# Attention pooling over 200 tokens on eight cores: other loads at the start, w2 spread on TensorE, and the last eight rows summed by matmuls

## The chip, the cores and the metric

The kernel runs on all eight NeuronCores of one Trainium2 chip. Each core computes 64 of the 512 rows and nothing passes between cores. The metric is the device time in microseconds of the slowest core. A run that is reported as T us holds somewhat more than the longest span in its profile.

Names used below: TensorE (PE) does matmuls and PEld is its weight load, VectorE is DVE, ScalarE is ACT, GpSimd is POOL, SyncE is SP. L-numbers are lines of the kernel's file.

## The reference

```
for each row b of 512, with x[b] of 200 x 128, cand[b] of 128, mask[b] of 200:
    h      = concat(x, cand, x * cand) @ W1 + b1          # 200 x 128, W1 is 384 x 128
    h      = where(h >= 0, h, a * h)
    scores = h @ W2 + b2                                   # 200
    w      = softmax(where(mask, scores, -inf))            # over 200 tokens
    out[b] = sum_t w[t] * x[t]                             # 128
```

Everything is float32.

## The kernel before, in words

The host gives x feature-major: 128 features on the partitions, then row and token. With W1 cut into W1a, W1b and W1c, the hidden layer of one row is one product: W_eff = W1a + cand * W1c (per row, 128 x 128) times x, plus a bias per row, bias = W1b^T cand + b1. Two rows make a pair (one bank of PSUM each), four rows a quad, two quads a group.

- **w_eff.** VectorE builds it row by row (`build_w`, L323) for eight quads, from a copy of w1a in a bank of PSUM (the first two rows from SBUF). GpSimd builds the other eight (L207, L211).
- **Hidden layer.** TensorE (`hidden_pair`, L449 to L463) multiplies into three banks in turn. ScalarE applies relu with the bias (L250) and frees the bank.
- **Scores.** Since where(h >= 0, h, a h) = a h + (1-a) relu(h), the score is a dot of x (`x_dots`, L483) plus a dot of relu (`relu_dots`, L493), both of the matmul kind with six-column weights, gathered in one bank. The weights of the x dots come from w1a, w1c, w2 and the candidates, on VectorE (L382, L360).
- **Softmax.** VectorE adds the mask and takes the maximum (`mask_and_max`, L335), ScalarE takes exponentials with their total (`exps_of`, L269), VectorE cuts the result into three bfloat16 parts (`cut`, L351 and L356).
- **Weighted sums.** TensorE spreads the weights of each row to all 128 partitions (`spread_weights`, L523), and VectorE multiplies with x and sums over tokens (`weighted_sums`, L343), one instruction for each row. Totals are spread with a matmul (L499), and one product with their reciprocal gives y, which SyncE stores.

The order on every engine is written out by hand. TensorE's main part is

```
for k in range(1, 6):
    hidden(2 * k + 1)
    hidden(2 * k + 2)
    spread_weights(k - 1)
    x_dots(k)
    relu_dots(k)
```

and around it stand a start (L536 to L550) and a tail (L557 to L574). Groups 0 to 6 hold eight rows each, groups 7 and 8 four; group 7's and 8's weights are spread whole in float32, and the last group uses other banks. Before the loop TensorE multiplies zeros: nine fills ahead of pair 0, three between pairs 0 and 1.

**Loads.** On SyncE's queue: first (w1c and candidates, 96 KB), then x in chunks of 2, 2, 4, 4, 4, 4 rows (100 KB a row), late masks (175 KB), and chunks of 8, 8, 8, 8, 8, 4. On ScalarE's queue: w1a (64 KB), second (w2 copied to every partition, and small fields, 74 KB), third (W1b, b1, row_at, 96.5 KB), early masks (50 KB). Each load has a semaphore of its own.

## Time and profile before

| | |
|---|---|
| median of 3 runs | 59.6 us (58.34 to 60.53) |
| the profiled execution | 58.75 us |
| its longest span (core 3 of 8) | 57.0 us |
| spans of the eight cores | 55.1 to 57.0 us |
| busy on core 3: PE, PEld, DVE, ACT, POOL | 49.3, 33.5, 40.0, 32.4, 21.5 us |

The page shows the slowest core. Its shares are averages over the whole span; what bounds a stage is read from the chain of waits and from windows over that stage. The ends of matmuls are modelled. A float32 matmul shows as two records. A wait for several semaphores is put down to the one that came last in the profile, so a wait for a load can carry an engine's name.

### The profile page before, as it was taken

The numbers are of one execution on the slowest core, as the hardware profiler recorded it, in microseconds if no ns is written. First come the engines' busy times: TensorE is split into PE (matmuls) and PEld (weight loads), VectorE is DVE, ScalarE is ACT, GpSimd is POOL, SyncE is SP. The second block draws the span as 40 slices with busy tenths as digits, with TensorE's granted clock in tenths as the row PEclk, the third lists the DMA queues.
The fourth block names the chain that finished last, engine by engine and source line by source line (L and its number), as shares of the span: only waits on it lengthen the run. The fifth ranks groups of instructions, "written<-read, shape, count | busy, mean of one in ns | idle before, by whom it ended". The sixth has DMA issues, their size and how long they took to land.

```text
span 57.0 us, 1409 instructions; the slowest of 8 cores (55.1 to 57.0 us)
## 1 busy us (share of the span) xinstructions
PE 49.3 (87%) x476; PEld 33.5 (59%) x476; DVE 40.0 (70%) x210; ACT 32.4 (57%) x100; POOL 21.5 (38%) x25
## 2 busy tenths in 40 slices
PE   0997899999999799999999999999979996778400
PEld 0331849676599359759957956965946563226200
DVE  2049899746079769587867947948976958659950
ACT  0190600599879907964992992996693755651000
POOL 6109739999901990393095089400000000000000
PEclk9999999999999999999999999999999999999975
DMA  0695899999999999994000000000000000000001
GB/s 0 167 142 93 254 278 271 342 292 325 340 328 306 351 356 344 308 321 183 25 12 0 0 0 0 0 0 12 0 0 0 0 0 6 0 0 0 12 0 23
DMA packets 2743, 7.25 MB, mean 127 GB/s; under 512 B 560, under 2 KB 1456, under 8 KB 2736
## 3 DMA queue, kind: packets, MB, share of 16 engines
q1 hardware_dynamic: 2160, 6.86, 39.1%
q10 hardware_dynamic: 576, 0.29, 3.1%
q8 instruction: 4, 0.07, 0.5%
q14 instruction: 3, 0.02, 0.1%
HBM read 7.12 MB, written 0.03 MB: 126 GB/s over the span
## 4 chain that ended last, share of the span: by engine, by line
PE 57%; DVE 29%; DMA 5%; issue 4%; ACT 1%; DVEq 0%
PE h_bank L461 34%; DVE product L343 12%; PE s_bank L483 9%; DVE w_eff L323 8%; PE s_bank L493 6%; DMA w1a<-w1a_in 5%; PE w_banks L523 4%; DVE neg_score L335 2%; DVE parts L356 2%; PE h_bank L534 2%; DVE less L351 2%; ACT exps L269 1%; PE w_banks L499 1%; DVE inv_total L421 1%; PE w_banks L542 1%
## 5 line engine op out<-in xcount | busy, mean ns | idle before, releaser
L461 PE MATMUL h_bank<-x,w_eff 128*128 128x200 f32 x128 | 26.7, 356 | 0.7 <-DVE w_eff L323 0.6
L461 PEld LDWEIGHTS h_bank<-x,w_eff 128*128 128x128 f32 x128 | 22.3, 198 | 5.4 <-issue 3.2
L250 ACT ACTIVATE relu<-h_bank,bias 128x200 f32<-128x200 f32 x64 | 22.2, 432 | 2.4 <-PE h_bank L461 2.4
L343 DVE CUSTOM_DVE_ANT_0 product<-w_banks,x 128x200 f32<-128x200 f32 x60 | 18.2, 361 | 4.5 <-PE w_banks L523 4.5
L207 POOL TENSOR_TENSOR w_eff<-first 128x512 f32<-128x512 f32 x8 | 8.3, 1042 | 8.7 <-DVE parts L356 4.6
L211 POOL TENSOR_TENSOR w_eff<-w_eff,w1a 128x512 f32<-128x512 f32 x8 | 10.2, 1280 | 0.6
L269 ACT ACTIVATE exps<-neg_score,neg_max 128x200 f32<-128x200 f32 x9 | 4.2, 461 | 8.3 <-DVE neg_max L335 8.3
L323 DVE SCALAR_TENSOR_TENSOR w_eff<-first,w_banks 128x128 f32<-128x128 f32 x30 | 8.2, 341 | 0.0
L483 PE MATMUL s_bank<-x,x_weights 128*6 128x200 f32 x120 | 6.8, 334 | 0.0
L493 PE MATMUL s_bank<-relu,relu_weights 128*6 128x200 f32 x120 | 6.7, 333 | 0.0
L534 PE MATMUL h_bank<-zeros 128*128 128x512 bf16 x12 | 5.5, 632 | 1.3 <-POOL zeros L220 1.3
L335 DVE CUSTOM_DVE_ANT_0 neg_score<-s_bank,mask_add 128x200 f32<-128x200 f32 x8 | 2.9, 365 | 4.0 <-PE s_bank L493 2.7
L343 DVE DVE_READ_ACCUMULATOR2_ANT weighted<- 128x1 f32 x64 | 5.3, 83 | 0.0
L493 PEld LDWEIGHTS s_bank<-relu,relu_weights 128*6 128x6 f32 x120 | 3.2, 88 | 1.9 <-issue 0.2
L259 ACT ACTIVATE mask_add<-mask_add,row_const 128x200 f32<-128x200 f32 x9 | 4.1, 460 | 0.0
L523 PE MATMUL w_banks<-parts,ones_at 6*128 6x200 bf16 x56 | 3.0, 252 | 1.2 <-DVE parts L356 0.8
L216 POOL TENSOR_SCALAR mask_add<-mask 128x400 f32<-128x400 uint8 (+2 forms) x3 | 2.1, 692 | 4.9 <-DVE parts L356 4.9
L534 PEld LDWEIGHTS h_bank<-zeros 128*128 128x128 bf16 x12 | 1.6, 144 | 3.7 <-issue 2.4
L483 PEld LDWEIGHTS s_bank<-x,x_weights 128*6 128x6 f32 x120 | 2.3, 86 | 2.4 <-issue 1.3
L351 DVE SCALAR_TENSOR_TENSOR less<-exps,second 128x200 f32<-128x200 bf16 x7 | 3.0, 424 | 0.6 <-ACT exps L269 0.6
L356 DVE SCALAR_TENSOR_TENSOR parts<-less,second 128x200 f32<-128x200 bf16 x7 | 3.0, 427 | 0.2
L523 PEld LDWEIGHTS w_banks<-parts,ones_at 6*128 6x128 bf16 x56 | 1.0, 92 | 3.3 <-DVE parts L356 1.5
(49 smaller groups left out, 23.7 us busy)
## 6 DMA issues: line engine op xcount, KB each, us to landing
x<-x_in SPq DMA_DIRECT2D x5, 800.0 KB, 14.9
x<-x_in SPq DMA_DIRECT2D x5, 400.0 KB, 9.8
x<-x_in SPq DMA_DIRECT2D x2, 200.0 KB, 5.5
mask<-mask_in SPq DMA_DIRECT2D x1, 175.0 KB, 9.4
third<-third_in ACTq DMA_DIRECT2D x1, 96.5 KB, 6.5
first<-first_in SPq DMA_DIRECT2D x1, 96.0 KB, 2.6
second<-second_in ACTq DMA_DIRECT2D x1, 74.0 KB, 4.8
w1a<-w1a_in ACTq DMA_DIRECT2D x1, 64.0 KB, 2.8
```

The source lines that it names most:

```text
L207: nc.gpsimd.tensor_tensor(w_eff[:, rows, :], of("w1c").unsqueeze(1).to_broadcast([P, QUAD, H]), of("cand")[:, rows].unsqueeze(2).to_broadc ...
L211: nc.gpsimd.tensor_tensor(w_eff[:, rows, :], w_eff[:, rows, :], w1a[:, :].unsqueeze(1).to_broadcast([P, QUAD, H]), ALU.add).then_inc(pool_ ...
L250: done = nc.scalar.activation(relu[:, row, :], h_bank[pair % H_BANKS][:, i * TOKENS:(i + 1) * TOKENS], ACT.Relu, bias=bias[:, row:row + 1])
L269: nc.scalar.activation(exps[:, k % 2, :], neg_score[:, k % 2, :], ACT.Exp, scale=-1.0, bias=neg_max[:, k % 2:k % 2 + 1], accum_out=totals[ ...
L323: nc.vector.scalar_tensor_tensor(w_eff[:, row, :], of("w1c"), of("cand")[:, row:row + 1], w1a_from, ALU.mult, ALU.add).then_inc(built, 1)
L343: done = nc.vector.tensor_tensor_reduce(product[:, (r + (k == GROUPS - 1)) * QUAD + g, :], spread_at(k, g, r), x[:, row, :], scale=1.0, sc ...
L351: nc.vector.scalar_tensor_tensor(less[:, :], upper_halves(whole), of("less_high"), whole, ALU.mult, ALU.add).then_inc(less_ready, 1)
L461: done = nc.tensor.matmul(h_bank[pair % H_BANKS][:, i * TOKENS:(i + 1) * TOKENS], w_eff[:, row, :], x[:, row, :], start=True, stop=True)
L483: nc.tensor.matmul(scores(k, g), x_weights[:, row, :], x[:, row, :], start=(r == 0), stop=False)
L493: done = nc.tensor.matmul(scores(k, g), relu_weights[:, r, :], relu[:, row_of(k, r, g), :], start=False, stop=(r == n - 1))
L523: nc.tensor.matmul(spread_at(k, g, r), ones[at, r, :], weights[at], start=True, stop=True).then_inc(spread, 1)
L534: nc.tensor.matmul(h_bank[1][:, :], zeros[:, 0:P], zeros[:, 0:512], start=True, stop=True)
```

## The change

**Loads.** ScalarE's queue begins with w1a, w1c and the candidates as one load (160 KB), then w2 as one row (512 bytes), third (now row_at and column_of, 40 KB) and the early masks. SyncE's queue begins with one load of 474.5 KB, which holds W1b, b1, a, b2, w2 and the small fields (149 columns) and the first four rows of x; x and these fields lie in one tensor, `lead`. After the other chunks of x comes a new load, `last_x`, the last eight rows with tokens on the partitions (100 partitions, 819 KB).

**Start.** TensorE does 12 fills, then spreads w2 to all partitions by a matmul with a row of ones, then the bias; pairs 0 to 5 follow one another, with the constant matmul between pairs 3 and 4, and the dots of group 0 come behind them in one piece.

**Builds.** VectorE builds quads 0, 1, 3, 4 and 6 from the bank, and 8, 11 and 13 from w1a in SBUF, behind the cuts of groups 1, 2 and 3.

**Tail.** There are eight groups of eight rows. Group 7 is not spread: its exponentials are turned by two matmuls to have tokens on the partitions, copied to SBUF, and multiplied with `last_x` in 16 matmuls; ScalarE scales by the reciprocal of the total and stores the eight rows in two DMAs of its own.

In the order of TensorE's instructions, from the program's start, before (h_bank takes the hidden layer, s_bank the scores, w_banks the rest):

```order
L534 MATMUL h_bank<-zeros 128x512 x9
L461 MATMUL h_bank<-x,w_eff 128x200 x2
L534 MATMUL h_bank<-zeros 128x512 x3
L461 MATMUL h_bank<-x,w_eff 128x200 x2
L542 MATMUL w_banks<-first,third 128x64
L483 MATMUL s_bank<-x,x_weights 6x200 x4
L461 MATMUL h_bank<-x,w_eff 128x200 x2
L529 MATMUL w_banks<-lin_bias,all_ones 128x64
L461 MATMUL h_bank<-x,w_eff 128x200 x2
L493 MATMUL s_bank<-relu,relu_weights 6x200 x4
L461 MATMUL h_bank<-x,w_eff 128x200 x4
```

and of the change, at the same place:

```order
L524 MATMUL h_bank<-zeros 128x512 x12
L530 MATMUL w_banks<-w_row,all_ones 128x128
L533 MATMUL w_banks<-lead 128x64
L442 MATMUL h_bank<-lead,w_eff 128x200 x8
L519 MATMUL w_banks<-lin_bias,all_ones 128x64
L442 MATMUL h_bank<-lead,w_eff 128x200 x4
L462 MATMUL s_bank<-lead,x_weights 6x200 x8
L471 MATMUL s_bank<-relu,relu_weights 6x200 x8
```

The fills between the pairs are gone, the bias stands ahead of pair 0, and the dots of group 0 stand behind pair 5.

On VectorE behind the row constants of group 0, before:

```order
L323 SCALAR_TENSOR_TENSOR w_eff<-first,w_banks 128x128 x4
L335 ISA neg_score,neg_max<-s_bank,mask_add 128x200
L335 ISA neg_max 128x1
L323 SCALAR_TENSOR_TENSOR w_eff<-first,w_banks 128x128 x4
L351 SCALAR_TENSOR_TENSOR less<-exps,second 128x200
L356 SCALAR_TENSOR_TENSOR parts<-less,second 128x200
L323 SCALAR_TENSOR_TENSOR w_eff<-first,w_banks 128x128 x4
```

and of the change:

```order
L327 ISA neg_score,neg_max<-s_bank,mask_add 128x200
L327 ISA neg_max 128x1
L315 SCALAR_TENSOR_TENSOR w_eff<-lead,w_banks 128x128 x4
L343 SCALAR_TENSOR_TENSOR less<-exps,lead 128x200
L348 SCALAR_TENSOR_TENSOR parts<-less,lead 128x200
```

One build is left between maximum and cut; the one behind the cut and the one ahead of the maximum have moved into later groups.

At the end of TensorE's program, behind the spread of group 5, of the change:

```order
L462 MATMUL s_bank<-lead,x_weights 6x200 x8
L471 MATMUL s_bank<-relu,relu_weights 6x200 x8
L442 MATMUL h_bank<-lead,w_eff 128x200 x4
L462 MATMUL s_bank<-lead,x_weights 6x200 x8
L471 MATMUL s_bank<-relu,relu_weights 6x200 x8
L495 MATMUL w_banks<-parts,ones_at 128x200 x8
L477 MATMUL h_bank<-totals_at,all_ones 128x16
L502 MATMUL h_bank<-third,exps 100x16 x2
L512 MATMUL h_bank<-last_x,last_weights 2x128 x16
```

The last quad's hidden layer is in one piece now, and where two small groups were scored and spread there is one group, scored and not spread, and the turn and the sums over tokens.

```
-X_CHUNKS = [2, 2, 4, 4, 4, 4, 8, 8, 8, 8, 8, 4]
+X_CHUNKS = [4, 4, 4, 4, 4, 8, 8, 8, 8, 8, 4]
 X_STARTS = [sum(X_CHUNKS[:i]) for i in range(len(X_CHUNKS))]
-MASK_WITH = 5
+MASK_WITH = 4
 EARLY_MASKS = 2
 PAIR = 2
 PAIRS = ROWS // PAIR
 QUAD_PAIRS = QUAD // PAIR
 H_BANKS = 3
-WARM_UPS = 9
-FILLS = 3
+WARM_UPS = 12
...
+BANK_QUADS = [0, 1, 3, 4, 6]
+LATE_QUADS = [8, 11, 13]
...
-FIRST = {"w1c": H, "cand": ROWS}
-SECOND = {"w2_row": H, "w2": 1, "a": 1, "b2": 1, "less_high": 1, "less_middle": 1, "part_0": 1, "place": PLACES,
+FIRST = {"w1a": H, "w1c": H, "cand": ROWS}
+SECOND = {"w1b": H, "w2": 1, "a": 1, "b1": 1, "b2": 1, "less_high": 1, "less_middle": 1, "part_0": 1, "place": PLACES,
           "place_of_column": PLACES * USED}
-THIRD = {"w1b": H, "b1": 1, "row_at": ROWS}
-
-
-def columns(fields):
-
-    at, found = 0, {}
+THIRD = {"row_at": ROWS, "column_of": GROUP_ROWS * PLACES}
...
-        last_scores = h_bank[PAIRS % H_BANKS]
+        w2_ps = w_banks[:, 2, 0:H]
+        last_weights_bank, last_sums_bank = h_bank[PAIRS % H_BANKS], h_bank[(PAIRS - 2) % H_BANKS]
+        last_weights_ps = last_weights_bank[0:HALF, 0:2 * GROUP_ROWS * PLACES].rearrange(
+            "p (c g r m) -> p c g r m", c=2, g=QUAD, r=PLACES)
         totals_ps = w_banks[:, QUAD - 1, PLACES * TOKENS:PLACES * TOKENS + TOTALS_ROWS]
-        last_totals_ps = w_banks[:, 0, PLACES * TOKENS:PLACES * TOKENS + ROWS - TOTALS_ROWS]
+        last_totals_ps = h_bank[(PAIRS - 1) % H_BANKS][:, 0:OUT_ROWS - TOTALS_ROWS]
...
-            sp.dma_start(first[:, :], first_in).then_inc(first_loaded, 16)
+            ahead = LEAD_COLS + X_CHUNKS[0] * TOKENS
+            sp.dma_start(lead[:, FIRST_COLS:ahead], lead_in).then_inc(x_loaded[0], 16)
             for i, n in enumerate(X_CHUNKS):
+                if i == 0:
+                    continue
                 rows = slice(X_STARTS[i], X_STARTS[i] + n)
-                at = slice(X_STARTS[i] * P * TOKENS, (X_STARTS[i] + n) * P * TOKENS)
+                at = slice((X_STARTS[i] - X_CHUNKS[0]) * P * TOKENS, (X_STARTS[i] - X_CHUNKS[0] + n) * P * TOKENS)
                 sp.dma_start(x[:, rows, :], x_in[at].rearrange("(p n t) -> p n t", p=P, t=TOKENS)
                              ).then_inc(x_loaded[i], 16)
                 if i == MASK_WITH:
                     sp.dma_start(mask[:, EARLY_MASKS:, :], mask_in[:, EARLY_MASKS:, :]).then_inc(late_masks_loaded, 16)
+            sp.dma_start(last_x[:, :, :, :], last_x_in).then_inc(last_x_loaded, 16)
...
-            act.dma_start(w1a[:, :], w1a_in).then_inc(w1a_loaded, 16)
-            act.dma_start(second[:, :], second_in).then_inc(second_loaded, 16)
+            act.dma_start(lead[:, 0:FIRST_COLS], first_in).then_inc(first_loaded, 16)
+            act.dma_start(w2_row[:, :], w2_in).then_inc(w2_loaded, 16)
             act.dma_start(third[:, :], third_in).then_inc(third_loaded, 16)
             act.dma_start(mask[:, 0:EARLY_MASKS, :], mask_in[:, 0:EARLY_MASKS, :]).then_inc(masks_loaded, 16)
-            act.wait_ge(w1a_loaded, 16)
-            nc.scalar.copy(w1a_ps, w1a[:, :]).then_inc(w1a_copied, 1)
-            act.wait_ge(second_loaded, 16)
+            act.wait_ge(first_loaded, 16)
+            nc.scalar.copy(w1a_ps, w1a).then_inc(w1a_copied, 1)
+            act.wait_ge(x_loaded[0], 16)
             nc.scalar.activation(w2_lin[:, :], of("w2"), ACT.Copy, scale=of("a")).then_inc(w2_scaled, 1)
+            act.wait_ge(bias_summed, 1)
+            nc.scalar.activation(bias[:, :], bias_ps, ACT.Identity, bias=of("b1")).then_inc(bias_ready, 1)
             act.wait_ge(w2_scaled, 1)
             nc.scalar.activation(w2_pos[:, :], w2_lin[:, :], ACT.Identity, bias=of("w2"), scale=-1.0
                                  ).then_inc(w2_scaled, 1)
+            act.wait_ge(bias_ready, 1)
+            nc.scalar.activation(lin_bias[:, :], bias[:, :], ACT.Copy, scale=w2_lin[:, :]).then_inc(lin_bias_ready, 1)
             act.wait_ge(w2_scaled, 2)
             nc.scalar.activation(relu_weights[:, :, :].rearrange("p r u -> p (r u)"), of("place_of_column"), ACT.Copy,
                                  scale=w2_pos[:, :]).then_inc(w2_placed, 1)
-            act.wait_ge(third_loaded, 16)
-            act.wait_ge(bias_summed, 1)
-            nc.scalar.activation(bias[:, :], bias_ps, ACT.Identity, bias=of("b1")).then_inc(bias_ready, 1)
-            act.wait_ge(bias_ready, 1)
-            nc.scalar.activation(lin_bias[:, :], bias[:, :], ACT.Copy, scale=w2_lin[:, :]).then_inc(lin_bias_ready, 1)
-            relus(0)
-            for pair in range(1, 4):
+            for pair in range(6):
                 relus(pair)
             mask_for(0)
-            relus(4)
-            relus(5)
             nc.scalar.activation(ones_at[:, :, :], of("place").unsqueeze(2).to_broadcast([P, PLACES, P]), ACT.Copy
                                  ).then_inc(ones_set, 1)
-            for k in range(FULL_GROUPS - 1):
+            for k in range(LAST - 1):
                 exps_of(k)
                 relus(4 * k + 6)
                 mask_for(k + 1)
                 relus(4 * k + 7)
                 relus(4 * k + 8)
-                if k == 4:
-                    nc.scalar.activation(whole_ones_at[:, :, :],
-                                         of("place").unsqueeze(2).to_broadcast([P, PLACES, P]), ACT.Copy
-                                         ).then_inc(ones_set, 1)
                 relus(4 * k + 9)
-            mask_for(7)
-            exps_of(6)
+            mask_for(LAST)
+            exps_of(LAST - 1)
             relus(30)
-            mask_for(8)
             relus(31)
-            exps_of(7)
-            exps_of(8)
+            exps_of(LAST)
+            act.wait_ge(last_turned, 2)
+            nc.scalar.copy(last_weights[:, :, :, :, :], last_weights_ps).then_inc(last_weights_ready, 1)
+            act.wait_ge(last_inverse_ready, 1)
+            act.wait_ge(last_summed, 1)
+            nc.scalar.activation(last_y[:, :], last_sums_bank[:, 0:D], ACT.Copy, scale=last_inverse[:, :]
+                                 ).then_inc(last_y_ready, 1)
+            act.wait_ge(last_y_ready, 1)
+            for r in range(PLACES):
+                act.dma_start(last_out[r], last_y[r::QUADRANT, :]).then_inc(last_stored, 16)
+            act.wait_ge(last_stored, 16 * PLACES)
...
+                    build_row(row, w1a_ps if quad in BANK_QUADS else w1a)
...
-            dve.wait_ge(second_loaded, 16)
-            for i, part in enumerate((w1a[:, :], of("w1c"))):
-                nc.vector.tensor_tensor_reduce(product[:, i, 0:H], part, of("w2_row"), scale=of("a"), scalar=0.0,
+            dve.wait_ge(x_loaded[0], 16)
+            dve.wait_ge(w2_spread, 1)
+            for i, part in enumerate((w1a, of("w1c"))):
+                nc.vector.tensor_tensor_reduce(product[:, i, 0:H], w2_ps, part, scale=of("a"), scalar=0.0,
                                                op0=ALU.mult, op1=ALU.add, accum_out=wx[:, i:i + 1]
...
-            build_w(8)
+            nc.vector.tensor_reduce(row_const[:, :], const_at[:, :].rearrange("p (k s) -> p k s", k=GROUPS),
+                                    mybir.AxisListType.X, ALU.add).then_inc(const_ready, 1)
             mask_and_max(0)
-            build_w(11)
+            build_w(6)
             cut(0)
-            build_w(13)
             for k in range(5):
                 weighted_sums(k, 0)
                 weighted_sums(k, 1)
...
                 weighted_sums(k, 2)
                 weighted_sums(k, 3)
                 cut(k + 1)
+                if k < len(LATE_QUADS):
+                    build_w(LATE_QUADS[k])
...
             weighted_sums(5, QUAD - 1)
             mask_and_max(6)
             cut(6)
-            mask_and_max(7)
+            place_totals(TOTALS_GROUPS, LAST, TOTALS_ROWS, OUT_ROWS).then_inc(totals_placed, 1)
+            mask_and_max(LAST)
             weighted_sums(6, 0)
             weighted_sums(6, 1)
-            mask_and_max(8)
+            dve.wait_ge(exp_ready, GROUPS)
+            nc.vector.reciprocal(last_inverse[:, :], totals[:, LAST:GROUPS]).then_inc(last_inverse_ready, 1)
             weighted_sums(6, 2)
+            dve.wait_ge(totals_spread, 2)
+            nc.vector.reciprocal(inv_total[:, TOTALS_ROWS:OUT_ROWS], last_totals_ps).then_inc(inverse_ready, 1)
             weighted_sums(6, 3)
-            for g in range(QUAD):
-                weighted_sums(7, g)
-            dve.wait_ge(exp_ready, GROUPS)
-            place_totals(5, FULL_GROUPS, TOTALS_ROWS, FULL_ROWS)
-            place_totals(FULL_GROUPS, GROUPS, FULL_ROWS, ROWS).then_inc(totals_placed, 1)
-            weighted_sums(8, 0)
-            weighted_sums(8, 1)
-            dve.wait_ge(totals_spread, 2)
-            nc.vector.reciprocal(inv_total[:, TOTALS_ROWS:ROWS], last_totals_ps).then_inc(inverse_ready, 1)
-            weighted_sums(8, 2)
-            weighted_sums(8, 3)
             dve.wait_ge(inverse_ready, 1)
-            dve.wait_ge(weights_used, sums_done(GROUPS - 1, QUAD - 1))
+            dve.wait_ge(weights_used, sums_done(LAST - 1, QUAD - 1))
             nc.vector.tensor_tensor(y[:, :], weighted[:, :], inv_total[:, :], ALU.mult).then_inc(y_ready, 1)
...
                         if k == 0 and r == 0 and g == QUAD - 1:
-                            pe.wait_ge(built, len(DVE_QUADS) * QUAD)
+                            pe.wait_ge(built, len(BANK_QUADS) * QUAD)
...
+            def turn_last_weights():
+                pe.wait_ge(relu_ready, PAIRS)
+                pe.wait_ge(exp_ready, GROUPS)
+                for c in range(2):
+                    nc.tensor.matmul(last_weights_ps[:, c].rearrange("p g r m -> p (g r m)"),
+                                     exps[:, LAST % 2, c * HALF:(c + 1) * HALF], of("column_of"), start=True, stop=True
+                                     ).then_inc(last_turned, 1)
+
+            def last_weighted_sums():
+                pe.wait_ge(last_x_loaded, 16)
+                pe.wait_ge(last_weights_ready, 1)
+                for r in range(PLACES):
+                    for c in range(2):
+                        for g in range(QUAD):
+                            done = nc.tensor.matmul(last_sums_bank[QUADRANT * g:QUADRANT * g + PLACES, 0:D],
+                                                    last_weights[:, c, g, r, :], last_x[:, c, r * QUAD + g, :],
+                                                    start=(r == 0 and c == 0), stop=(r == PLACES - 1 and c == 1))
+                done.then_inc(last_summed, 1)
...
             fill(WARM_UPS)
-            hidden_pair(0)
-            fill(FILLS)
-            hidden_pair(1)
-            pe.wait_ge(third_loaded, 16)
+            pe.wait_ge(ones_filled, 1)
+            pe.wait_ge(w2_loaded, 16)
+            nc.tensor.matmul(w2_ps, all_ones[0:1, :], w2_row[:, :], start=True, stop=True).then_inc(w2_spread, 1)
+            pe.wait_ge(first_loaded, 16)
+            pe.wait_ge(x_loaded[0], 16)
             nc.tensor.matmul(bias_ps, of("w1b"), of("cand"), start=True, stop=True).then_inc(bias_summed, 1)
-            x_dots(0, range(0, 1))
-            hidden_pair(2)
+            hidden(0)
+            hidden(1)
             constants()
-            hidden_pair(3)
-            relu_dots(0, range(0, 1))
             hidden(2)
-            x_dots(0, range(1, 2))
-            relu_dots(0, range(1, 2))
+            x_dots(0)
+            relu_dots(0)
...
             hidden(13)
-            hidden_pair(28)
+            hidden(14)
             spread_weights(5, (totals_ps, slice(0, TOTALS_ROWS)))
-            hidden_pair(29)
             x_dots(6)
             relu_dots(6)
-            hidden_pair(30)
-            x_dots(7)
-            relu_dots(7)
+            hidden(15)
+            x_dots(LAST)
+            relu_dots(LAST)
             spread_weights(6)
-            hidden_pair(31)
-            x_dots(8)
-            relu_dots(8)
-            spread_weights(7)
-            pe.wait_ge(max_ready, GROUPS)
-            spread_weights(8)
             pe.wait_ge(totals_placed, 2)
-            spread_totals(last_totals_ps, slice(TOTALS_ROWS, ROWS))
+            spread_totals(last_totals_ps, slice(TOTALS_ROWS, OUT_ROWS))
+            turn_last_weights()
+            last_weighted_sums()
...
```

## Rows read from the trace of the kernel before

**Rows 1.** Cores: span and mean granted clock, the slowest and the fastest.
```profile
core 3: 57.0 us, clock 0.981
...
core 6: 55.1 us, clock 0.979
```

**Rows 2.** Chain of waits, core 3, first 25 us: start us, us, what.
```profile
7.59 1.28 PE h_bank L534 x3
...
15.48 0.38 PE s_bank L493 x8
...
16.37 1.04 DVE w_eff L323 x4
...
19.30 0.34 PE w_banks L523 x5
19.64 0.80 PE s_bank L483 x16
20.44 0.68 PE s_bank L493 x16
21.12 2.91 PE h_bank L461 x16
```

**Rows 3.** Windows, core 3: stretch, length, busy of PE, PEld, DVE, ACT, POOL, clock, DMA share, GB/s.
```profile
10.00:11.00 1.00, 1.00 (x12) 0.54 (x11) 1.00 (x5) 0.34 (x2) 1.00 (x3) 1.00 0.92 342
21.12:25.79 4.67, 4.67 (x57) 3.55 (x57) 3.52 (x20) 3.45 (x11) 2.26 (x3) 1.00 0.97 329
```

**Rows 4.** Timeline, core 3, start: start us, us, engine, line, operation [idle before <-releaser].
```profile
1.32 4.02 PE L534 MATMUL h_bank<-zeros 128*128 128x512 bf16 x9 [1.32 <-POOL zeros L220]
...
5.92 1.67 PE L461 MATMUL h_bank<-x,w_eff 128*128 128x200 f32 x4 [0.58 <-DVE w_eff L323]
...
10.00 0.53 PE L542 MATMUL w_banks<-first,third 128*128 128x64 f32 x2
...
11.23 2.64 ACT L250 ACTIVATE relu<-h_bank,bias 128x200 f32<-128x200 f32 x8
```

**Rows 5.** Timeline of TensorE, core 4, its first pairs.
```profile
5.43 0.92 PE L461 MATMUL h_bank<-x,w_eff 128*128 128x200 f32 x4 [0.54 <-DMA x<-x_in]
```

**Rows 6.** Windows, core 4, while its first pairs run.
```profile
5.00:6.00 1.00, 0.57 (x3) 0.60 (x4) 1.00 (x5) 0.48 (x2) 0.92 (x2) 1.00 0.85 161
```

**Rows 7.** Chain of waits, start, core 1 and then core 5: loads of x.
```profile
1.64 6.30 DMA x<-x_in
...
2.11 7.79 DMA x<-x_in
```

**Rows 8.** Landing times of the 12 loads of x, core 2 and then core 3.
```profile
DMA to landing us min/median/max: 2.9/11.1/18.8
...
DMA to landing us min/median/max: 4.6/11.0/19.0
```

**Rows 9.** Groups by line and shape, core 3: VectorE's builds.
```profile
L323 DVE SCALAR_TENSOR_TENSOR w_eff<-first,w_banks 128x128 f32<-128x128 f32 x30 | 8.2, 341 | 0.0
...
L323 DVE SCALAR_TENSOR_TENSOR w_eff<-first,w1a 128x128 f32<-128x128 f32 x2 | 0.6, 349 | 2.4 <-DMA w1a<-w1a_in 2.4
```

**Rows 10.** The page's slices (40 of 1.43 us): GB/s of the loads.
```profile
GB/s 0 167 142 93 254 278 271 342 292 325 340 328 306 351 356 344 308 321 183 25 12 0 0 0 0 0 0 12 0 0 0 0 0 6 0 0 0 12 0 23
```

**Rows 11.** Timeline, core 3, tail.
```profile
39.71 2.30 PE L461 MATMUL h_bank<-x,w_eff 128*128 128x200 f32 x12
...
43.53 0.36 DVE L343 CUSTOM_DVE_ANT_0 product<-w_banks,x 128x200 f32<-128x200 f32 x1
43.81 0.08 DVE L343 DVE_READ_ACCUMULATOR2_ANT weighted<- 128x1 f32 x1
43.81 0.36 DVE L343 CUSTOM_DVE_ANT_0 product<-w_banks,x 128x200 f32<-128x200 f32 x1
...
46.20 0.46 ACT L269 ACTIVATE exps<-neg_score,neg_max 128x200 f32<-128x200 f32 x1 [0.94 <-DVE neg_max L335]
...
53.48 0.40 PE L499 MATMUL w_banks<-totals_at,all_ones 128*128 128x24 f32 x2 [0.49 <-DVE totals_at L365]
...
55.10 0.35 SPq L199 DMA_DIRECT2D out<-y  x1
```

195 lines of the change are left out of this document (88 added, 107 removed).

## The prediction

> **What bounds the kernel now.** I start with the cores, since the slowest one sets the time. They spread from 55.1 to 57.0 us [rows 1], although every core runs the same program, so something that varies from core to core costs up to 1.9 us. The profiled execution took 58.75 us, which is 1.75 more than its longest span and 0.85 under the median of 59.6; I do the sum on core 3 and carry the difference over to the median.
>
> The chain of waits of core 3 falls into three parts [rows 2]. First a start, until the relu dots of group 0 end at 15.86. Then the groups: the windows show TensorE busy for 4.67 of 4.67 us in each, VectorE for 3.52 and ScalarE for 3.45 [rows 3]. Here TensorE alone is the bound, and four hidden pairs cost 2.91, so 0.73 each [rows 2]. Last the tail, from the hidden layer of quad 13 at 39.7 [rows 11] to the end at 57.0, in which VectorE's weighted sums and ScalarE's exponentials alternate with TensorE.
>
> The start deserves a second look, as the cores differ there. On core 3 the first two pairs are four records in 1.67 us; on core 4 four records take 0.92 [rows 4, 5]. That is TensorE at its lower level (1.2 GHz) against the higher (2.4 GHz), though the granted clock reads 1.00 for both cores [rows 3, 6]. On core 3 the fills ended, the engine stood idle for 0.58 us, and the bias matmul at 10.0 was still long (0.53 for two records of 64 columns). On core 4 the engine was already fast when its gap came. The start also waits for x: the chunk issued at 1.64 took 6.30 us to land on core 1, the one issued at 2.11 took 7.79 on core 5 [rows 7].
>
> **The start, step by step.** After the change TensorE runs 12 fills, then the matmul that spreads w2, then the bias matmul, and only then hidden pairs 0 to 5 in one row. Nine fills took 4.02 us from 1.32 on, 0.43 apart [rows 4]; twelve end near 6.5. The w2 matmul is priced like the bias matmul of before, 0.53 for two records [rows 4]: 7.0.
>
> Then it waits for the lead load, a size that the trace does not show: 474.5 KB on SP's queue, issued at 0.74, with 160 KB (w1a, w1c, candidates) on ScalarE's. The nearest rows: x chunk 0 with all that was queued with or ahead of it is 434 KB and landed 2.9 to 4.6 us after its issue at 1.17 [rows 8], so at 4.1 to 5.8; chunk 1 with its company is 731 KB and landed at 7.9 on core 1; chunk 2, with 1.18 MB, at 9.9 on core 5 [rows 7]. The lead with its company is 635 to 726 KB and is issued 0.43 earlier. A gain on 4.1 has no reason, so the bounds are 4.1 and 9.9; interpolating by bytes gives 6.5 to 7.5, and I take 7.0. That lies where the fills and w2 end, so they cover it just so. With the bias matmul (0.4) pair 0 starts at 7.5.
>
> Here the trace and a rule differ. A 200 KB chunk needed 6.30 us from issue to landing on core 1 [rows 7]. The Trainium skill, "DMA: Bandwidth & Descriptors", Latency and other measured facts, puts the fixed cost of a DMA at about 2 us and makes HBM latency its main part. By that and the 342 GB/s that the profile has at 10 us an estimate for the lead would be 5 us, and pair 0 would not wait for it at all; the sum would then be 0.5 us lower.
>
> From pair 0: pairs 0 and 1 take 1.45. ScalarE gets the bias, then does four small operations of about 0.3 each and the first relus (0.69 a pair, eight records in 2.64 [rows 4]), so the relus of pair 0 end 2.1 after pair 0 began. Pair 3 waits for them, pair 4 and 5 for those of pairs 1 and 2: pair 5 ends 4.6 after the start. The x dots (0.80) and relu dots (0.68) of group 0 follow, 1.48 for both [rows 2], so group 0 is scored 6.15 after pair 0: at 13.65, against 15.86. **Gain 2.2.** Three fills (1.28 [rows 2]), 0.6 a pair from the lower level, and the waits between pairs are what goes. VectorE's own chain has its last early build at about 12 and the mask's constants behind it at 12.5, before the scores; this holds if the 160 KB land by 6.
>
> **Group 1.** Before, VectorE put a quad's build (1.04) ahead of cut 0 and another behind it [rows 2], and TensorE's spread of group 0 had to wait until 19.30 for the last builds, since they read w1a from the bank it writes. From 15.86 to 21.12 are 5.26 us. Now the quads 8, 11 and 13 read w1a from SBUF and stand behind cuts 1 to 3, so the spread needs only cut 0. That is ready 2.4 after the scores (maximum 0.37, build 1.04 beside the exponentials' 0.6 [rows 11], cut 0.8), while TensorE has 2.91 of hidden work. The group takes 4.67. **Gain 0.6.**
>
> **Groups 2 to 5.** Unchanged for TensorE. VectorE gets 1.04 more in three of them: 3.52 + 1.04 = 4.56 of 4.67. Its cut comes about 0.5 us before TensorE needs it, so I price the move at 0; that 0.5 is all the cover. The build from SBUF costs 349 ns against 341 from the bank [rows 9]. The 819 KB of token-major x come last on SP's queue. Loads are almost over after slice 20 of 40, so at 28.5 us [rows 10]; at the 308 to 356 GB/s of the slices before, 819 KB take 2.7 more, and they are used after 45: nothing.
>
> **The tail.** Group 6 of work (quads 13 and 14) starts at 13.65 + 5 x 4.67 = 37.0, against 39.7. From there, in us: hidden layer 2.91, spread of group 5 with totals 0.93, dots of group 6 1.48, hidden quad 15 1.45. TensorE is at 6.8. VectorE had the spread at 3.7, then six weighted sums (0.285 each, from start to start [rows 11]), a reciprocal, two sums more and the maximum of group 6: 6.7. ScalarE's exponentials stand ahead of the relus of pairs 30 and 31: 0.6 + 1.4 brings them to 8.7. The relu dots of the last group end at 9.4, its maximum at 9.85, its exponentials at 10.45. Turning the weights is two matmuls priced as the 24-column totals matmul, 0.40 each [rows 11]: 11.3. The copy 0.3: 11.7. The 16 matmuls over tokens are 32 records of 128 columns. As x dots (16 records of 200 columns in 0.80 [rows 2], weights of 6 columns) they cost 1.0; as hidden records (16 in 2.91) 3.7. With two-column weights in four quadrants the x dots are nearest, and I take 1.3: 13.1. Scaling 0.35, first DMA issue 0.45, and from the second issue 1.9 as from 55.10 to 57.0 [rows 11]: 15.8. VectorE's other branch: eight sums after 9.9, two small reciprocals, the product and its store, 14.9; it is hidden. The tail was 17.3. **Gain 1.5.** What it loses is one maximum, one exponential, one small group's spread, and eight weighted sums (2.3) on VectorE.
>
> **Sum:** 2.2 + 0.6 + 1.5 = 4.3. Core 3 goes from 57.0 to 52.7, the execution from 58.75 to 54.45, the median from 59.6 to **55.3**.
>
> **Rivals.**
> A. *The lead lands at about 5*, and TensorE starts as soon as fills and w2 are done: 0.5 less, and the sums at 1.0 another 0.3: 54.5. This is what the rule cited above would do. The 2.9 us of chunk 0 on core 2 [rows 8] speak for it, the 6.30 of chunk 1 against it. 0.14.
> B. *The lead is late*: 8.2 instead of 7.0 on the slowest core, with a gap behind w2 that leaves TensorE at its lower level for three pairs (0.6 each), as on core 3: 55.3 + 1.2 + 1.8 = 58.3. For it: one load now carries what pair 0, bias, w2 and x weights all wait for. 0.17.
> C. *VectorE becomes the bound* in the three groups with a late build. If a group takes it 0.5 more than I count, TensorE waits 0.5 in each: 56.8. The margin of 0.11 speaks for it. 0.08.
> D. *The token-major sums run like full matmuls*, 3.7 instead of 1.3: 57.7. 0.07.
> E. *Slower.* The place is the same wait for the lead. Should it land at 9.9 (the latest time seen for chunk 2), that is 2.9 late; w2, bias and four pairs run at the lower level, 0.3 + 2.4; sum 60.9. It decides from a landing of 9.8 on; below that the change does not lose. 0.04.
> That the change does not do what it says would show only in the removed wait for builds; the instruction order shows that wait with five quads now, so I give it nothing.
> My forecast keeps 0.50.
>
> **Numbers.** The range goes from 53.4 (A with quicker landings on all cores) to 58.3 (B); it leaves out E and the edges of B and D. A change under 2% (1.2 us) can't be told from none. Faster by more needs under 58.4: the forecast, A, C, D and most of B, 0.87. Within 2%: 0.09. Slower: 0.04.
>
> **What would show it.** Pair 0 near 7.5 and records of 0.33 us from there; group 0 scored near 13.7 on the slowest core; no wait for builds ahead of the spread of group 0; 4.67 between groups; VectorE at 4.5 in three groups; 16 token sums in 1.3; the last store issued 13.9 after quad 13. The cores should lie closer together, since no fill stands between pairs. It is wrong if the lead lands after 8.5, if the idle time behind the fills keeps the clock down, or if the tail's serial chain through ScalarE takes over 16.

## The result, and the profile after

The changed kernel is slower: 67.68 us (67.30 to 68.44, 6 runs) where the kernel before takes 59.25 (58.33 to 60.53, 6 runs on the same chip). The ratio is 1.157, with a 95% interval of 1.145 to 1.168. In some executions of either kernel the cores of a die show a lower granted clock and the time is some per cent longer, so every ratio here compares only the quicker runs of both kernels. 55.3 was forecast, with 58.3 as the upper end. The profiled execution took 67.47. Its cores spread by 4.9 us, where those of before spread by 1.9 [rows 1]:

```profile
core 2: 65.6 us, clock 0.874
core 3: 61.8 us, clock 0.924
...
core 6: 60.7 us, clock 0.946
```

I read core 2, one of the two slowest, against the sum of the prediction, which gave the slowest core 52.7. This is TensorE's timeline (start us, us, engine, line, operation, idle time before and its releaser), to be laid beside [rows 4] and [rows 11]:

```profile
1.32 4.40 PE L524 MATMUL h_bank<-zeros 128*128 128x512 bf16 x12 [1.32 <-POOL zeros L216]
6.33 0.45 PE L530 MATMUL w_banks<-w_row,all_ones 1*128 1x128 f32 x2 [0.61 <-DMA w_row<-w_in]
7.37 0.43 PE L533 MATMUL w_banks<-lead 128*128 128x64 f32 x2 [0.59 <-DMA lead<-first_in]
9.98 5.38 PE L442 MATMUL h_bank<-lead,w_eff 128*128 128x200 f32 x16 [2.17 <-DVE w_eff L315]
...
18.36 2.99 PE L442 MATMUL h_bank<-lead,w_eff 128*128 128x200 f32 x16
...
31.34 0.92 PE L442 MATMUL h_bank<-lead,w_eff 128*128 128x200 f32 x4 [1.31 <-ACT relu L245]
...
37.64 0.92 PE L442 MATMUL h_bank<-lead,w_eff 128*128 128x200 f32 x4 [1.38 <-ACT relu L245]
...
44.35 0.92 PE L442 MATMUL h_bank<-lead,w_eff 128*128 128x200 f32 x4 [1.79 <-ACT relu L245]
...
45.49 1.44 PE L462 MATMUL s_bank<-lead,x_weights 128*6 128x200 f32 x16
46.68 1.58 PE L471 MATMUL s_bank<-relu,relu_weights 128*6 128x200 f32 x16
48.19 3.39 PE L442 MATMUL h_bank<-lead,w_eff 128*128 128x200 f32 x16
...
60.55 1.89 PE L512 MATMUL h_bank<-last_x,last_weights 100*2 100x128 f32 x32 [0.36 <-ACT last_weights L301]
```

Nearly all of the 12.9 us between 52.7 and 65.6 can be found in it (the three parts give 12.8; the terms of the forecast add up to 52.8 before rounding).

- **The start, 4.7.** Pair 0 begins at 9.98, not 7.5, behind 2.17 us in which TensorE waits for VectorE's builds; its first 16 records then take 5.38, against 2.99 for 16 from 18.36 on. The hidden layer that follows group 0's scores begins at 18.4 instead of 13.65, where the forecast had it.
- **The groups, 6.5.** From 18.4 to 48.2 are 29.8 us, where five times 4.67 was 23.35. Three groups have a new idle time of 1.31, 1.38 and 1.79, and after the third the dots and the hidden layer are long as well.
- **The tail, 1.6.** 17.4 from the hidden layer at 48.2 to the end, where 15.8 was forecast; the sums over tokens take 1.89.

The stretches with long matmuls are those in which the granted clock fell. Windows of core 2: stretch, length, busy time of PE, PEld, DVE, ACT, POOL, clock, DMA share, GB/s.

```profile
5.00:10.00 5.00, 1.63 (x9) 0.72 (x7) 2.65 (x3) 1.42 (x6) 2.30 (x2) 0.81 0.91 248
10.00:15.00 5.00, 5.00 (x15) 5.00 (x16) 4.65 (x20) 2.11 (x6) 2.14 (x2) 0.51 1.01 325
23.11:28.08 4.97, 4.97 (x58) 3.85 (x59) 4.76 (x15) 3.44 (x11) 3.41 (x3) 1.00 0.92 278
28.08:34.38 6.30, 4.99 (x58) 3.57 (x57) 6.26 (x25) 3.44 (x11) 2.36 (x3) 1.00 0.25 68
```

TensorE was busy 1.63 of 5 us from 5 to 10, and from 10 to 15 it ran at the lower of its two levels (0.51 of full speed). The last row shows a group after the change: TensorE has 4.99 us of work in 6.30, as before [rows 3], but VectorE is now busy for 6.26 of them, where I had counted 4.56.

What fills VectorE stands in the groups by line and shape (count, busy us, mean ns, idle before). It answers to [rows 9]:

```profile
L315 DVE SCALAR_TENSOR_TENSOR w_eff<-lead 128x128 f32<-128x128 f32 x14 | 12.0, 916 | 6.1 <-DMA lead<-first_in 6.1
L203 POOL TENSOR_TENSOR w_eff<-lead 128x512 f32<-128x512 f32 x8 | 8.4, 1055 | 14.1 <-DMA lead<-first_in 5.8
...
L315 DVE SCALAR_TENSOR_TENSOR w_eff<-lead,w_banks 128x128 f32<-128x128 f32 x18 | 4.9, 339 | 0.0
```

The same instruction on the same shape takes 339 ns with w1a from the bank (`w_banks`) and 916 in the mean with both tensors from SBUF (`lead` alone). The mean mixes two kinds: five of these 14 builds ran without a GpSimd operation beside them and took 0.34 to 0.35 us, and the nine that ran beside one took 0.77 to 1.44, 1.23 in the mean. The timeline shows what runs beside it, once in the start and once in a group:

```profile
7.35 2.57 DVE L315 SCALAR_TENSOR_TENSOR w_eff<-lead 128x128 f32<-128x128 f32 x2 [6.09 <-DMA lead<-first_in]
...
7.40 1.04 POOL L203 TENSOR_TENSOR w_eff<-lead 128x512 f32<-128x512 f32 x1 [5.79 <-DMA lead<-first_in]
...
8.52 1.26 POOL L207 TENSOR_TENSOR w_eff<-w_eff,lead 128x512 f32<-128x512 f32 x1
...
25.52 3.02 DVE L315 SCALAR_TENSOR_TENSOR w_eff<-lead 128x128 f32<-128x128 f32 x4
...
25.68 1.08 POOL L203 TENSOR_TENSOR w_eff<-lead 128x512 f32<-128x512 f32 x1 [1.48 <-DVE parts L348]
...
26.84 1.29 POOL L207 TENSOR_TENSOR w_eff<-w_eff,lead 128x512 f32<-128x512 f32 x1
```

VectorE's two builds end at 9.92, just after GpSimd's two operations at 9.78; the four of quad 8 end at 28.54, after GpSimd's at 28.13. One by one, these four take 0.35 (begun before GpSimd's operation), 1.14, 1.44 and 0.34 (after GpSimd's last). VectorE seems to advance mainly where one GpSimd operation ends and the next begins, while GpSimd hardly loses (1055 ns here against 1042 in the kernel before). The change brought them together in both places. In the start GpSimd no longer waits for ScalarE's copy of w1a (the change drops `pool.wait_ge(w1a_copied, 1)`), so both engines begin on the same landing. In the groups VectorE's late build stands behind the cut (`parts`), which is also what releases GpSimd's. The Trainium skill, "SBUF — State Buffer", Who interferes with whom, has this as a rule: a VectorE instruction with two SBUF inputs contends with a GpSimd instruction that reads SBUF, because its second input comes through a read interface that the two share; whoever issues first keeps the shared pair for the whole instruction, and the other is blocked. The trace agrees on which instructions are slow, and each of the nine slow builds ends 0.14 to 0.18 us after a GpSimd operation does. On who goes first it does not show the rule: the build at 7.35 began 0.05 before GpSimd's operation and still took 1.23, while GpSimd took its usual 1.04. I had not used the rule.

### The profile page after: what moved, and what is told of

Read it like the earlier page. It is cut to its first block, busy times and chain, and to the rows that moved or that the text cites. A ratio compares the mean times of both kernels' runs of the same rounds, so it can differ in the third digit from the quotient of the medians.

```text
span 65.6 us, 1428 instructions; the slowest of 8 cores (60.7 to 65.6 us)
## 1 busy us (share of the span) xinstructions
PE 51.2 (78%) x498; PEld 36.1 (55%) x498; DVE 44.0 (67%) x190; ACT 31.8 (48%) x98; POOL 21.5 (33%) x25
## 4 chain that ended last, share of the span: by engine, by line
PE 54%; DVE 17%; DMA 10%; ACT 9%; issue 5%; DVEq 0%; ACTq 0%
PE h_bank L442 29%; DMA lead<-first_in 10%; PE s_bank L462 9%; PE s_bank L471 8%; DVE w_eff L315 7%; DVE product L335 7%; ACT relu L245 5%; ACT exps L261 4%; PE h_bank L512 3%; PE w_banks L495 3%; DVE neg_score L327 2%; PE h_bank L502 1%; ACT last_y L304 1%; PE w_banks L477 1%; DVE inv_total L409 0%
## 5 line engine op out<-in xcount | busy, mean ns | idle before, releaser
L442 PE MATMUL h_bank<-lead,w_eff 128*128 128x200 f32 x128 | 27.6, 368 | 6.7 <-ACT relu L245 4.5
L442 PEld LDWEIGHTS h_bank<-lead,w_eff 128*128 128x128 f32 x128 | 24.1, 210 | 10.3 <-issue 7.7
L335 DVE CUSTOM_DVE_ANT_0 product<-w_banks,lead 128x200 f32<-128x200 f32 x56 | 17.0, 357 | 2.8 <-PE w_banks L495 2.8
L315 DVE SCALAR_TENSOR_TENSOR w_eff<-lead 128x128 f32<-128x128 f32 x14 | 12.0, 916 | 6.1 <-DMA lead<-first_in 6.1
L203 POOL TENSOR_TENSOR w_eff<-lead 128x512 f32<-128x512 f32 x8 | 8.4, 1055 | 14.1 <-DMA lead<-first_in 5.8
L207 POOL TENSOR_TENSOR w_eff<-w_eff,lead 128x512 f32<-128x512 f32 x8 | 10.2, 1273 | 0.6
L462 PE MATMUL s_bank<-lead,x_weights 128*6 128x200 f32 x128 | 7.5, 356 | 0.0
L315 DVE SCALAR_TENSOR_TENSOR w_eff<-lead,w_banks 128x128 f32<-128x128 f32 x18 | 4.9, 339 | 0.0
L343 DVE SCALAR_TENSOR_TENSOR less<-exps,lead 128x200 f32<-128x200 bf16 x7 | 3.2, 458 | 0.6 <-ACT exps L261 0.6
L348 DVE SCALAR_TENSOR_TENSOR parts<-less,lead 128x200 f32<-128x200 bf16 x7 | 3.0, 427 | 0.2
## 6 DMA issues: line engine op xcount, KB each, us to landing
lead<-lead_in SPq DMA_DIRECT2D x1, 474.5 KB, 6.4
```

The costliest lines, as they stand in the source:

```text
L203: nc.gpsimd.tensor_tensor(w_eff[:, rows, :], of("w1c").unsqueeze(1).to_broadcast([P, QUAD, H]), of("cand")[:, rows].unsqueeze(2).to_broadc ...
L207: nc.gpsimd.tensor_tensor(w_eff[:, rows, :], w_eff[:, rows, :], w1a.unsqueeze(1).to_broadcast([P, QUAD, H]), ALU.add).then_inc(pool_built, 1)
L315: nc.vector.scalar_tensor_tensor(w_eff[:, row, :], of("w1c"), of("cand")[:, row:row + 1], w1a_from, ALU.mult, ALU.add).then_inc(built, 1)
L335: done = nc.vector.tensor_tensor_reduce(product[:, r * QUAD + g, :], spread_at(g, r), x[:, row, :], scale=1.0, scalar=0.0, op0=ALU.mult, o ...
L442: done = nc.tensor.matmul(h_bank[pair % H_BANKS][:, i * TOKENS:(i + 1) * TOKENS], w_eff[:, row, :], x[:, row, :], start=True, stop=True)
L462: nc.tensor.matmul(scores(g), x_weights[:, row, :], x[:, row, :], start=(r == 0), stop=False)
```

## Experiments

My theory (P): this contention is the main loss, through the late builds and through the start. Its rivals: (C) TensorE's clock falls in idle time, whatever the builds do; (D) the merged loads land late; and, from the second experiment on, (T) a granted clock of 0.81 that a denser start brings. Each batch has its own runs of the kernel before, and a time is compared within its batch. The batches ran on different chips (e13 and e14 on a fourth), and the changed kernel itself was not run again in them, so what is said between batches rests on ratios.

**First batch** (before: 58.0 us). Before too had cores with a mean clock of 0.82 to 0.85 in two of its seven runs here, at 63.3 and 63.8 us.

e1, GpSimd's late builds wait until VectorE's have ended:

```
-            pool.wait_ge(parts_ready, 2)
+            pool.wait_ge(built, (len(BANK_QUADS) + 1) * QUAD)
```

(and so for 3 and 4).

> The changed kernel, but GpSimd starts its builds of quads 12 and 14 and its last mask piece with quad 15 only when VectorE has finished its late build (quads 8, 11, 13), so that the two never run side by side. Theory P (an instruction of VectorE with two tensors from SBUF is held up while GpSimd runs, 0.92 us mean for 14 builds against 0.34): the 12 late builds fall to about 0.35 each, the three groups go from 6.3, 6.3 and 6.7 back to 4.7, the low clock behind them goes too, and the time falls from 67.7 to about 61. Rival L (VectorE simply has too much work in these groups, with or without GpSimd): builds stay near 0.75 to 0.86 and the time stays within 1 us of 67.7.

Measured: 60.9 us, ratio 1.052 (1.045 to 1.059); two of its five runs, with cores at 0.81, took 64.0 and 64.5. The 14 builds from SBUF mean 487 ns instead of 916; only the first two are still slow. On core 1 groups 2 to 5 take 4.68 to 4.75 each. The ratio falls from 1.157 to 1.052, so the late builds beside GpSimd cost the changed kernel about 6 us, on the path of rival C at three to four times its price. Core 5, one of the two slowest, shows what is left:

```profile
9.57 5.70 PE L442 MATMUL h_bank<-lead,w_eff 128*128 128x200 f32 x16 [1.99 <-DVE w_eff L315]
```

e2, the start alone: GpSimd's first build waits for VectorE's first two (`+ pool.wait_ge(built, SBUF_ROWS)`).

> The changed kernel, but GpSimd's first build waits for VectorE's first two builds. Theory P: these two take 0.6 together instead of 2.57, pair 0 starts about 2 us earlier on the slowest core, and since the gap behind the fills shrinks the clock rises earlier too: 64 to 66 us, against 67.7. Rival: the first load is what is late (it lands at 7.3 on the slowest core), and the two builds are slow for another reason, such as loads writing to SBUF at that time: 67 to 68.

Measured: 64.1 us, ratio 1.108 (1.100 to 1.117) instead of 1.157. The first two builds take 0.61 together and pair 0 begins at 6.7 to 7.8; the builds from SBUF mean 777, as the late ones are still slow. But something new came: all eight cores of the profiled run had a granted clock of 0.81 to the end, six of them from some 12 us on and cores 2 and 3 from 17.

e3, both waits.

> Both waits together. Theory P: the gains add up, 67.7 - 6.5 - 2.5 = 58.7, near or just under the kernel before (59.3). Rival L: 67. If the start is bound by the landing of the first loads, 60 to 61.

Measured: 61.7 us (61.6 to 63.0), with the builds from SBUF at 347 ns. The builds no longer meet GpSimd, and yet it is slower than with the late waits alone. The cores tell why:

```profile
core 0: 52.5 us, clock 0.970
...
core 3: 59.8 us, clock 0.823
```

Cores 2, 3, 6 and 7 were at 0.81: 16 hidden records took 3.57 instead of 2.99, and a group 5.57.

Core 0 kept its clock. It had pair 0 at 6.52, group 0 scored at 12.5, the tail in 15.8 and 52.5 at the end, where I had forecast 52.7. That the end fits is in part luck, because the start was 1.2 early and group 1 took 5.40 where 4.67 was forecast:

```profile
14.13 0.73 DVE L344 SCALAR_TENSOR_TENSOR less<-exps,lead 128x200 f32<-128x200 bf16 x1
14.90 1.08 DVE L349 SCALAR_TENSOR_TENSOR parts<-less,lead 128x200 f32<-128x200 bf16 x1
...
16.13 0.36 PE L496 MATMUL w_banks<-parts,ones_at 6*128 6x200 bf16 x8 [0.65 <-DVE parts L349]
```

These are the two steps of the cut of group 0. Each takes two operands from SBUF, needs 0.42 to 0.43 us when alone, and here ran beside GpSimd's builds, which an early start leaves unfinished at that time. So contention is not gone in this kernel: the cut still meets it.

e4, the cause put into the kernel before: quads 8, 11 and 13 are built where they were, but read w1a from SBUF.

```
-                    build_row(row, w1a_ps)
+                    build_row(row, w1a[:, :] if quad in (8, 11, 13) else w1a_ps)
```

> The kernel before, with one edit: VectorE's builds of quads 8, 11 and 13 read w1a from SBUF instead of the bank, at their old places beside GpSimd's builds. Theory P: those that run beside GpSimd take 0.8 to 1.0 instead of 0.34; the spread of group 0 waits for the last of them, so the time rises by 2 to 4 us, from 59.3 to 61 to 63. Rival L: the source of w1a does not matter (349 against 341 ns in the first trace) and the time stays at 59.3.

Measured: 63.2 us in one run, whose cores span 60.9 to 61.4, and 66.9 to 67.5 in the other four, in each of which at least two cores have a mean clock of 0.85 or less (in the profiled one, cores 0 and 1 are at 0.81 from 31 us on). The builds from SBUF took 721 ns in the mean on core 1, those from the bank 342. One operand's place costs 5 us in a kernel that is otherwise unchanged; the 63.2 is a single run, but no core of any of the five runs spans less than 60.5, where those of the kernel before span 55.1 to 56.2 outside the two runs named above.

**Second batch** (before: 58.0 us, and 57.9 over the runs that the ratios use).

e5, the changed kernel with all builds early from the bank (`BANK_QUADS = DVE_QUADS`, `LATE_QUADS = []`, their calls where before has them) and the start wait.

> The changed kernel, with quads 8, 11 and 13 built early from the bank, at the places that they had before, and GpSimd's first build held back until VectorE has done its first two: no VectorE build of the kernel then has both tensors in SBUF beside a GpSimd build. Theory P (SBUF shared by the two engines): the eighteen or so builds from the bank at 0.34 us each, groups 1 to 5 at 4.7 us, no idle of TensorE in front of relu L245 above 0.3 us; with the 55.3 of the prediction plus 1.0 for the held start, 56 to 58 us. Rival C (it is TensorE's clock that the gaps at the start bring down, whatever the builds do): first pairs at the lower clock still, 59 to 61 us. Rival T (a granted clock of 0.81 on some cores from about 12 us on, as in two of the runs so far): 61 to 62 us, with 5.57 us for each group on those cores.

Measured: 61.1 us (60.1 to 61.7), a miss for theory P. No build was slow, but with a start this early VectorE is not through with all builds when TensorE wants to spread group 0. On core 2 the second step of the cut took 1.31 us beside GpSimd instead of 0.43, and TensorE waited 0.73 for it and 0.66 for the last build. Windows of core 2 show rivals C and T in turn:

```profile
15.00:18.00 3.00, 1.60 (x12) 0.90 (x12) 2.60 (x6) 2.05 (x7) 2.61 (x4) 0.81 1.01 331
19.00:22.00 3.00, 3.00 (x25) 2.00 (x18) 1.56 (x11) 0.56 (x2) 0.74 (x1) 0.51 0.98 323
23.00:28.00 5.00, 5.00 (x55) 3.59 (x55) 2.42 (x18) 3.06 (x10) 2.31 (x2) 0.81 0.77 269
31.00:40.00 9.00, 9.00 (x112) 6.87 (x104) 6.68 (x39) 6.32 (x21) 3.63 (x4) 1.00 0.00 0
```

The clock is at 0.81 from about 15 us, at the lower level behind the waits, at 0.81 again to about 29, and then back at 1.00. Core 3 shows 0.81 from 15 to 29, cores 4 to 7 from about 15 to 20. So the 0.81 can also end again. On core 0, which had 1.00 in these stretches, group 1 took 6.33 us here and 5.40 in e3: with this start the late builds save the wait for the last build. The whole times (61.1 and 61.7) don't show that gain, as cores of both kernels are at 0.81.

e6, e3 with the loads split as before: w1a alone first on ScalarE's queue, w1c and candidates on SP's, then the second load, x in chunks of 2, 2, 4, ... rows (`X_CHUNKS = [2, 2, 4, 4, ...]`).

> The kernel with both of GpSimd's waits, its loads split as in the kernel before: 64 KB of w1a first on ScalarE's queue, w1c and the candidates on SyncE's, then the second load, then x in chunks from two rows on; w2 is still spread by a matmul and the last rows still summed by matmuls. Theory D (the merged loads land late): w1a lands at 3 to 4.5 us instead of 5 to 7, pair 0 at 5.5 to 6.5, a core that keeps its clock ends at 52 to 53 of span. Theory T (the granted clock goes to 0.81 after a dense start, on pairs of cores): four or more of the eight cores at 0.81 from about 12 us on and 61 to 62 us, as with the merged loads. If the merged loads were what brings the 0.81, no core shows it and the time is 54 to 56.

Measured: 57.4 us (56.5 to 58.2), about 4 us better than e3, on another chip. Pair 0 begins at 6.1 to 7.5, where theory D had 5.5 to 6.5. No core's mean clock is under 0.89; in three of the six runs one pair of cores has 0.89 to 0.91. The profiled run is not one of the three, but its cores 4 and 5 have 0.81 for 3 us, while TensorE is busy without a break, and then 1.00 again (core 4):

```profile
17.00:20.00 3.00, 3.00 (x46) 2.00 (x39) 2.17 (x15) 1.03 (x5) 2.68 (x3) 0.82 0.99 339
21.00:30.00 9.00, 9.00 (x112) 6.76 (x111) 8.46 (x46) 6.33 (x22) 4.65 (x4) 1.00 0.79 254
```

e7, old loads, old start (9 fills, pair, 3 fills, pair, ...) and w2 as a load; late builds with GpSimd waiting, and the new tail.

> The kernel before, from its loads to its order of pairs, fills, bias and sums of relu at the start, w2_row as a load: only the builds of quads 8, 11 and 13 are late and from SBUF (GpSimd waits for each of them), and the last rows are summed by matmuls on token-major x. Theory T (it is the dense start that brings the 0.81): start as before, group 0 scored at 15 to 16, no 0.81, 4.68 a group, the tail 15.8 after the last pair: 56 to 57.5 us against 58 to 59 before. If the late builds cost even with GpSimd waiting, a gap of 0.5 or more in each of groups 1 to 3: 58 to 60. If the 0.81 comes with the new tail or by chance, it shows here too: 61 or more.

e12 ran it again in the third batch:

> The kernel with the old loads and start, late builds with GpSimd waiting, and the new tail, without the tail fills: the control for the three others on this chip. 56.3 to 57.5 us undisturbed, 2 to 3% under the kernel before; its sums over tokens at 1.05 us on some cores and 1.7 to 1.9 on others.

Measured: 56.3 us in one run of e7 and 58.7 to 59.5 in the other three, which have cores with a mean clock of 0.90 to 0.94; in the third batch 56.8 (56.4 to 56.9 in four runs), ratio 0.978 (0.969 to 0.988). The builds from SBUF mean 348, and from 13.9 to 37.2 on core 3 of e7 are five groups of 4.67, the first of them group 1. With GpSimd kept away, the late builds cost nothing.

e8, before with the new tail alone.

> The kernel before with nothing but its end changed: eight rows to a group to the last, their sums by matmuls on a token-major copy of x. Every build stands where it stood. The prediction's term for this part is a gain of 1.5 us (15.8 from the last pair on instead of 17.3): 57 to 58 us where before takes 59. If the last load of x collides or the part is worth nothing: no change. If it costs (a chain of 32 small matmuls at the lower clock): slower by 1 us or more.

Measured: 57.5 us in 11 runs, ratio 0.994 (0.989 to 0.998). The gain is 0.4 us and not 1.5, which is within the 2% that can't be told from none. On core 1:

```profile
38.34 2.97 PE L446 MATMUL h_bank<-x,w_eff 128*128 128x200 f32 x16
...
46.95 0.86 PE L475 MATMUL s_bank<-relu,relu_weights 128*6 128x200 f32 x16 [0.99 <-ACT relu L243]
...
49.96 1.89 PE L516 MATMUL h_bank<-last_x,last_weights 100*2 100x128 f32 x32 [0.37 <-ACT last_weights L302]
```

From 38.34 to its end at 55.3 are 17.0. The sums take 1.89 where a core that keeps its clock takes 1.05. In this profile three cores take 1.89, with a tail of 17.0 to 17.3, and five take 1.05 or 1.06, with 16.1 to 16.4 (e12 has four and four). TensorE waits 0.99, 0.66 and 0.37 in this tail, and every one of the 11 runs has a core whose mean clock is 0.943 or less.

**Third batch** (before: 58.8 us over twelve runs, and 57.9 over the five that the ratios use; its lowest is 57.68). The tail with six fills (zeros, 512 columns) in those waits:

```
             x_dots(LAST)
+            pe.wait_ge(relu_ready, PAIRS - 2)
+            fill(3, last_weights_bank)
...
+            fill(2, last_weights_bank)
             turn_last_weights()
+            fill(1, s_bank)
```

e9 is e7 with them.

> The kernel with the old loads and start, late builds from SBUF with GpSimd waiting, and the new tail, plus six fills (zeros matmuls of 512 columns) where TensorE stands idle in the tail: three ahead of the last relu dots (idle 0.98), two ahead of the turn of the last weights (0.66), one ahead of the sums over tokens (0.37). If it is the idle time that takes TensorE's clock to its lower level on some cores in the tail (32 sums in 1.67 to 1.89 us there, 1.05 on the others), all cores do the sums in 1.05 and the longest span falls from 54.5 to 53.8: 55.5 to 56 us. If the fills delay the chain instead: 0.3 to 0.5 slower than the same kernel without them.

Measured: 56.05 us (one of six runs 59.4), ratio 0.966 (0.958 to 0.973), against 0.978 without. The sums took 1.05 or 1.06 on all eight cores. The fills are the only edit against e12, so it is the idle time that lowers the clock there, and filling it is worth 0.7 us. It lowers it on some cores only: in e12 four cores with the same waits kept their level.

e10 is e6 with them, e11 is e3 with them, on the same chip.

> The new order of the start (12 fills, w2 by a matmul, then pairs 0 to 5 in a row) on the old, split loads, both of GpSimd's waits, new tail with the six tail fills. Beside the kernel with merged loads on the same chip it tells what merging the loads costs. If merging is what makes the start late: pair 0 at 6 to 7.5 here, 0.5 to 1 earlier than there; 56 to 57 us. If the granted clock of 0.81 belongs to the dense start or to the chip, not to the loads, as many cores show it here as there.

> The changed kernel with both of GpSimd's waits and the six tail fills: merged loads. If the 0.81 came from the chip of the earlier runs: 56 to 57.5 us here and no core at 0.81. If it belongs to this kernel: four cores or more at 0.81 again and 61 to 62. Against the split loads on this chip: 0.5 to 1 us slower if the merged loads land late.

Measured: **55.5 us for e10 (55.3 to 55.8), ratio 0.958 (0.950 to 0.967)**, the fastest of the study; 61.8 us for e11, ratio 1.070 (1.057 to 1.082). Few runs of the kernel before stand behind these intervals, but all four of e10 lie under its lowest. In each of e11's five runs two to eight cores were at 0.81; in e10's four none. On e10's slowest core, core 4, the tail goes from 38.18 to 54.0: 15.8, the prediction's figure. Its start:

```profile
6.54 1.57 PE L444 MATMUL h_bank<-x,w_eff 128*128 128x200 f32 x8
8.38 1.59 PE L444 MATMUL h_bank<-x,w_eff 128*128 128x200 f32 x8 [0.27 <-DVE w_eff L316]
9.81 0.33 PE L521 MATMUL w_banks<-lin_bias,all_ones 128*128 128x64 f32 x2
11.29 1.59 PE L444 MATMUL h_bank<-x,w_eff 128*128 128x200 f32 x8 [1.15 <-issue]
...
17.75 0.36 PE L497 MATMUL w_banks<-parts,ones_at 6*128 6x200 bf16 x8 [0.49 <-DVE parts L349]
```

The last line is the spread of group 0, which waits for the cut here too (its first step took 1.29 beside GpSimd). On split loads there are short waits between the pairs on most cores. Two more kernels ask whether the loads or the missing waits bring the 0.81.

e14 is e10 with x in chunks of four rows from the first, so that pairs 0 and 1 wait for one transfer (`X_CHUNKS = [4, 4, 4, 4, 4, 8, ...]`).

> The fastest kernel so far (split loads, new order of the start, both of GpSimd's waits, six tail fills), with x in chunks of four rows from the first on instead of 2, 2, 4: pairs 0 and 1 then wait for one transfer, and no wait for x stands between them and pairs 2 and 3. If the unbroken run of real matmuls brings the 0.81, it comes here too, though the loads are split: 61 to 62 us. If it belongs to the merged loads: 55.5 to 56.3 and no core at 0.81.

Measured, with e13, on one more chip: 61.75 us beside 57.7 for before, ratio 1.067 (1.053 to 1.081), with four to eight cores at 0.81 in each of its four runs. Core 1, start and windows:

```profile
7.14 2.92 PE L444 MATMUL h_bank<-x,w_eff 128*128 128x200 f32 x16
9.90 0.33 PE L521 MATMUL w_banks<-lin_bias,all_ones 128*128 128x64 f32 x2
10.07 1.57 PE L444 MATMUL h_bank<-x,w_eff 128*128 128x200 f32 x8
```

```profile
10.00:12.00 2.00, 2.00 (x23) 1.62 (x25) 0.89 (x4) 1.85 (x6) 0.88 (x1) 0.98 1.01 324
12.00:14.00 2.00, 2.00 (x31) 1.26 (x24) 0.47 (x3) 1.28 (x5) 1.55 (x2) 0.81 1.02 353
14.00:20.00 6.00, 6.00 (x59) 4.59 (x59) 4.73 (x21) 4.05 (x13) 5.81 (x6) 0.81 1.01 325
```

TensorE works without a break from 7.14 on this core, and from 12 us on it has 0.81. Against e10 only the sizes of the first chunks differ, and the times by 6 us. But e10 ran on another chip and was not repeated on this one; there is only the kernel before to tie the two (57.9 there, 57.7 here).

e13 is e11 with four fills between pairs 1 and 2 (`+ fill(FILLS, s_bank)` between `hidden(0)` and `hidden(1)`).

> The changed kernel with both of GpSimd's waits and the six tail fills, and four fills (zeros, 0.27 each) between hidden pairs 1 and 2; loads merged. If it is the unbroken run of real matmuls from pair 0 on, on most cores at the same time, that brings the 0.81 about 4 us later: no core or few at 0.81 here, 56 to 57 us, 1.1 of them the fills. If it is the merged loads themselves (the kind of transfer, or what they do beside TensorE): four to eight cores at 0.81 as before and 62 to 63.

Measured: 57.6 and 57.7 us in two runs, in which no core was at 0.81; 61.9 to 62.3 in three, with two or four cores there. A gap of zeros seems to help on the merged loads, but two runs of five are too few to show it. Merging as such is not the cause, since e14 has the 0.81 on split loads. That both bring it by taking the waits out of the start on most cores at once is argued and not shown, and the profiles set limits to it: what the core itself does can't decide. In e3 cores 0 and 5 ran their first six pairs without a gap and kept 1.00, core 7 had a gap of 0.55 and fell; in e14 core 5 had one of 0.38 and fell; in e6 cores 2 and 3 ran without a gap and kept 1.00. The Trainium skill, "TensorE: Matmul & The Clock Gate", Part 1, tells of a peak-current limiter that takes a whole die to 13/16 of the clock under dense matmuls on several of its cores. The level agrees (0.81). The extent does not: here it came on pairs of cores (in e13 on 4 and 5 alone, or 6 and 7 alone) while the others of the die had mean clocks of 0.97 to 1.00, and the measurement decides. In e5 and e6 it also ended again, after 3 to 14 us.

## Why the prediction was wrong

**Groups 2 to 5, priced at 0: the step that failed most.** Its working took the build from SBUF at 349 ns [rows 9] and VectorE at 4.56 of 4.67. Those two builds of before ran while GpSimd was held back by its wait for the copy of w1a: on core 3 they ended at 4.22, and GpSimd's first operation began at 4.33. Beside GpSimd a build takes 0.77 to 1.44 us (1.23 in the mean), a quad 3.0 to 3.4 instead of 1.04, and VectorE is busy for 6.26 us in a group, which takes 6.2 to 6.7 instead of 4.67. So the margin of 0.11 was worked out from a duration that holds only while GpSimd stands still. On core 2 that is 5.2 us of longer groups and 1.2 of lower clock behind them; e1 gives back about 6 by its ratio. Rival C had this mechanism but 0.5 a group where 1.6, 1.6 and 2.0 were paid, and a chance of 0.08.

**Pair 0 at 7.5.** The landing of the lead was well placed for core 2: 6.4 us from issue at 0.74, so 7.1 where I took 7.0. Over the eight cores it landed at 5.1 to 5.5 on four, as rival A had it, and at 6.8 to 7.1 on the other four. What I let pass was the 160 KB on ScalarE's queue: "this holds if the 160 KB land by 6" was a condition on VectorE's chain, and they landed at 7.33 on core 2 and at about 5.8 on e3's core 0. Then the two first builds met GpSimd (2.57 instead of 0.61) because the change had removed GpSimd's wait, an edit that stands neither in my description of the change nor in the sum. Together 2.5 us, and TensorE, idle for 2.17, ran its next four pairs at the lower level, 2.4 more. That is rival B's mechanism, with another wait in front of it.

**Group 1, gain 0.6:** the spread of group 0 waits for no build any more, and on cores 0 and 2 of the changed kernel's profile the group takes 4.68. But that is luck: TensorE was late there, so the cut had time. On the six other cores, which scored group 0 earlier, it takes 5.25 to 5.35 (5.3 in the kernel before), and in e10's 5.02 to 5.44, with 0.29 to 0.71 of waiting for the cut on every core. The step that failed is the cut "ready 2.4 after the scores": beside GpSimd its two steps take 1.5 to 1.9 us instead of 0.85. With the old start (e7, e12) the cut mostly misses GpSimd and the group takes 4.67, so the gains of the start and of group 1 don't add up.

**The start's gain of 2.2** exists on a core that keeps its clock (e3's core 0 scored group 0 at 12.5; in e10 all eight cores score it between 13.3 and 14.3, where those of before do between 13.5 and 15.8). But kernels with this start had cores at 0.81, at 0.9 us a group, unless short waits were left in it. The prediction has nothing of the kind. It said that cores would lie closer together; they spread by 4.9.

**The tail, gain 1.5:** the length of 15.8 was met to 0.1 by e3's core 0 and by all cores of e10. The sums take 1.05 there where I took 1.3, so other steps took 0.25 more. On all eight cores of the changed kernel they took 1.89, at the lower level, behind waits that the sum did not look at for the clock. Alone the tail is worth 0.4 in e8: its cores that fall have 17.0 to 17.3, those that keep the level 16.1 to 16.4. Fills in the waits are worth 0.7.

**Sum by runs,** as ratios: 1.157 for the change, 1.052 without the late contention (e1), 0.958 for e10. Between the last two lie the start's contention, the clock behind it, the merged loads and the tail without its fills; they were not separated further. e10 keeps every idea of the change except the merged loads, adds the waits and fills, and gets 55.5 us. That this is near the forecast of 55.3 says little, as the forecast started from 59.6 and the kernel before takes 57.9 in the runs compared here: e10 gains 4.2%, where 7.2% was forecast.

**Open:** what exactly decides on the 0.81 (with e10's small waits it is absent in four of four runs, with e13's fills in two of five), why it takes some pairs of cores and not others, and why it ended in e5 and e6. How much later merged loads land was not measured alone; pair 0 began at 7.35 in the mean of e11's eight cores and at 6.73 in the mean of e10's.

## What to carry to other kernels

Before an instruction of VectorE gets a second operand from SBUF, or a wait of GpSimd is dropped, ask what GpSimd does at that time; a duration that was measured while GpSimd stood still says nothing for it. The same holds for an instruction that has always read SBUF twice, like the cut here, once a faster start moves it to where GpSimd is still at work. An operand in PSUM, or a wait that keeps the two apart, costs nothing where GpSimd has slack. When all cores run, a start without any gap can be the slower one, so compare granted clocks core by core. Try cheap matmuls in the short waits of TensorE in the tail; here six of them gained 0.7 us.

## What the hardware showed that I had not expected

- VectorE's 128x128 build with both tensors in SBUF: 347 ns alone, 1.23 us in the mean for the nine that ran beside GpSimd (3.5 times), while GpSimd's own 128x512 operation went from 1042 to 1055.
- A granted clock of 0.81 (3.57 instead of 2.99 for 16 hidden records, 5.57 instead of 4.68 a group) comes on pairs of cores, mostly from 12 to 17 us after the kernel's start. In e2, e3, e11 and e14 it stayed to the end, in e5 and e6 it ended after 3 to 14 us. It was there in all four runs with chunks of 4, 4, 4 rows in the first loads and in none of four with 2, 2, 4, on another chip.
- Waits of 0.99, 0.66 and 0.37 us in the tail are enough for the lower level on some cores (1.89 against 1.05 for the sums); six fills removed it on all eight.
- A load of 160 KB, first in its queue, took 4.6 us to land on one core and 6.6 on another, with eight cores loading.
